# Softmax rows normalised on GpSimd ahead of the transposes; a mixture of experts whose gates are read from PSUM

**Profile.** One profiled execution on the slowest core, in us unless ns is written; L12 is line 12 of the kernel. 1 busy time (PEld: TensorE's weight loads), 2 busy tenths in 40 slices (PEclk: granted clock), 3 DMA queues, 4 the chain that ended last, 5 costly groups with the idle time before them and its releaser, 6 DMA issues. The chain is left out here.

```text
span 2281.8 us, 54429 instructions
## 1 busy us (share of the span) xinstructions
PE 2071.9 (91%) x22556; PEld 1710.5 (75%) x22556; DVE 1443.4 (63%) x3140; ACT 1042.5 (46%) x2044; POOL 512.0 (22%) x530
## 2 busy tenths in 40 slices
PE   6999999999999999778888659999999999948884
PEld 4777777777777777567777559999999999947763
DVE  6666666666666666268998845555555545526885
ACT  3666565666656566134454323342443433314442
POOL 1000000000000000024444322434324333325542
PEclk9999999999999999899999869999999999979996
DMA  7001020100101001302110040000220000020000
GB/s 256 15 10 52 11 95 10 54 30 32 45 17 45 12 11 39 120 30 68 48 39 19 10 163 8 16 12 21 72 67 30 17 16 30 12 99 32 10 11 19
DMA packets 59989, 97.15 MB, mean 43 GB/s; under 512 B 7720, under 2 KB 50480, under 8 KB 57392
## 3 DMA queue, kind: packets, MB, share of 16 engines
q1 hardware_dynamic: 54048, 74.08, 10.0%
q10 hardware_dynamic: 5696, 19.59, 2.2%
HBM read 70.45 MB, written 23.20 MB: 41 GB/s over the span
## 5 line engine op out<-in xcount | busy, mean ns | idle before, releaser
L734 DVE CUSTOM_DVE_ANT_0 a_sm<-psum,a_strip 128x1024 f32<-128x1024 f32 x256 | 311.7, 1218 | 33.0 <-PE psum L577 33.0
L662 ACT ACTIVATE a_sm<-a_sm,a_mn 128x1024 f32<-128x1024 f32 x256 | 293.4, 1146 | 29.4 <-DVE a_mn L734 29.3
L667 ACT ACTIVATE a_pT<-psum 128x512 f32<-128x512 f32 x256 | 152.9, 597 | 302.5 <-PE psum L590 302.5
L590 PEld LDWEIGHTS psum<-ident,a_sm 128*128 128x128 f32 x2048 | 219.8, 141 | 83.6 <-issue 57.5
L590 PE MATMUL psum<-ident,a_sm 128*128 128x128 f32 x2048 | 280.0, 280 | 1.1 <-ACT a_pT L667 1.0
L741 DVE COPY a_pT<-psum 128x512 f32<-128x512 f32 x256 | 176.3, 689 | 131.7 <-PE psum L590 131.7
L605 PE MATMUL psum<-a_pT,a_V 128*64 128x256 f32 x2048 | 249.0, 385 | 1.3 <-DVE a_o L752 1.3
L1143 POOL TENSOR_TENSOR b_x_in<-b_x_in,b_bo_a 128x512 f32<-128x512 f32 x8 | 10.2, 1280 | 910.6 <-POOLq L528 910.6
L605 PEld LDWEIGHTS psum<-a_pT,a_V 128*64 128x64 f32 x2048 | 135.7, 136 | 77.8 <-issue 22.1
L1656 ACT ACTIVATE g_val<-psum 128x512 f32<-128x512 f32 x64 | 38.2, 597 | 220.1 <-PE psum L1567 220.0
L577 PE MATMUL psum<-a_KH,a_QH 64*128 64x512 f32 x512 | 114.6, 443 | 2.5 <-DVE a_mn L734 2.5
(11 more groups left out here) (314 smaller groups left out, 4347.8 us busy)
## 6 DMA issues: line engine op xcount, KB each, us to landing
a_strip<-table SPq DMA_DIRECT2D x16, 960.0 KB, 6.6
oT<-a_o SPq DMA_DIRECT2D x64, 128.0 KB, 1.9
b_oT_in<-oT SPq DMA_DIRECT2D x8, 1024.0 KB, 5.5
a_raw<-in_a_wqkv SPq DMA_DIRECT2D x7, 384.0 KB, 3.4
s_x<-in_x_rev SPq DMA_DIRECT2D x4, 512.0 KB, 7.7
vb<-s_zero SPq DMA_DIRECT2D x8, 256.0 KB, 2.9
b_x_in<-in_x SPq DMA_DIRECT2D x8, 256.0 KB, 5.6
b_vb_in<-vb SPq DMA_DIRECT2D x8, 256.0 KB, 5.5
```

The costliest lines, as they stand in the source:

```text
L590: last = pe.transpose(psum[:, 4 + j, k * P:(k + 1) * P], sm[:, st % RING, kt * P:(kt + 1) * P], ident[:, :])
L662: a.activation(sm[:, st % RING, :], sm[:, st % RING, :], ACT.Exp, scale=-1.0, bias=mn[:, at:at + 1], accum_out=rsum[:, at:at + 1]).then_in ...
L667: a.activation(probs(st, 0), psum[:, 4, :].rearrange("p (k q) -> p k q", k=4), ACT.Copy).then_inc(sig("pT_act"), 1)
L734: v.tensor_tensor_reduce(out=sm[:, st % RING, :], in0=scores_banks(hl).rearrange("p c n -> p (c n)"), in1=strip[:, pair % 2, hl, qt * P:qt ...
```

**Starting point.**

| what | value |
|---|---|
| median of 3 runs | 2289.02 us (2284.88 to 2291.69) |
| profiled execution, its own time | 2283.67 us |
| span of the profiled execution | 2281.8 us |
| busy in the span: TensorE, VectorE, ScalarE, GpSimd | 2071.9, 1443.4, 1042.5, 512.0 us |
| 55 to 928 us (self-attention): TensorE, VectorE, ScalarE, GpSimd | 869.06, 562.74, 531.07, 0.00 us |
| 1100 to 1330 us (mixture): TensorE, VectorE, ScalarE, GpSimd | 175.03, 192.39, 94.50, 89.83 us |
| granted TensorE clock in those two stretches | 1.00, 0.91 of full speed |

**Reference program.**

```python
# self-attention, 16 heads
dots = jnp.einsum('bhid,bhjd->bhij', q, k) * scale + _rel_bias(rel_emb, n)[None]
attn = jax.nn.softmax(dots, axis=-1)
out = jnp.einsum('bhij,bhjd->bhid', attn, v)
...
# cross-attention (q from x, k and v from the context, 4 windows)
q = (x @ Wq).reshape(B, NQ, H, DH).transpose(0, 2, 1, 3)
return out @ Wo + bo
...
# mixture
p1 = jnp.einsum('bsh,eoh->bseo', nf, mlp1_weight) + mlp1_bias
g = jnp.minimum(p1[..., 0::2], LIMIT)
lin = jnp.clip(p1[..., 1::2], -LIMIT, LIMIT)
act = g * jax.nn.sigmoid(ALPHA * g) * (lin + 1.0)
p2 = jnp.einsum('bsei,ehi->bseh', act, mlp2_weight) + mlp2_bias
combined = jnp.einsum('bseh,bse->bsh', p2, combine)
```

**Change tried.** In the self-attention the inverse of each row sum is taken per head tile, and GpSimd multiplies the exponentials by it in SBUF before TensorE turns them. The four matmuls that spread the inverses are gone, and ScalarE copies the finished product out of PSUM alone.

In the mixture ScalarE reads the gate half of the first matmul from PSUM, with the bias in the activation; the limit of 7 is applied behind the activation. The bias of the linear half is added by a matmul of full height against a table of picks, so VectorE clips that half in one operation. The query and output projections of the cross-attention are done as three fp32r passes with weights and columns split into a high and a low part, not as fp32. The exponential of the gating weights takes the place of two sigmoids. The last step has a list of its own on TensorE, ScalarE and VectorE, and some entries of the ScalarE and GpSimd lists change places. The core of the diff:

```diff
                 def transposed(n, hl):
                     st = 2 * n + hl
-                    pe.wait_ge(sig("exps"), st + 1)
+                    pe.wait_ge(sig("scaled"), st + 1)
...
-                            pe.matmul(bank_o[rows, 0:GQ], V[:, b, kt, rows], pT[:, g % 2, hl, kt, :],
-                                      start=kt == 0, stop=kt == KT - 1)
+                            last = pe.matmul(bank_o[rows, 0:GQ], V[:, b, kt, rows], pT[:, g % 2, hl, kt, :],
+                                             start=kt == 0, stop=kt == KT - 1)
                     if half:
-                        pe.wait_ge(sig("inverse"), g + 1)
-                        for t in range(2):
-                            for hl in range(2):
-                                at = (4 * g + 2 * t + hl) % SUMS
-                                last = pe.matmul(bank_o[hl * DH:(hl + 1) * DH, GQ + t * P:GQ + (t + 1) * P],
-                                                 rsum[:, at:at + 1].broadcast_to([P, DH]), ident[:, :], start=True, stop=True)
                         last.then_inc(sig("o_ps"), 1)
...
-                def spread_inverse(g):
+                def stored(g):
                     a.wait_ge(sig("o_ps"), g + 1)
-                    if g:
-                        a.wait_ge(sig("o_out"), g)
-                    a.activation(inv[:, :], bank_o[:, GQ:2 * GQ], ACT.Copy).then_inc(sig("inv_out"), 1)
+                    if g >= 2:
+                        a.wait_ge(sig(f"st{g % 2}"), 16 * (g // 2))
+                    a.activation(o[:, g % 2, :], bank_o[:, 0:GQ], ACT.Copy).then_inc(sig("o_out"), 1)
...
+                def scaled(st):
+                    at = st % SUMS
+                    g.wait_ge(sig("inverse"), st + 1)
+                    g.tensor_tensor(sm[:, st % RING, :], sm[:, st % RING, :], rsum[:, at:at + 1].broadcast_to([P, T]),
+                                    ALU.mult).then_inc(sig("scaled"), 1)
+
+                for st in range(2 * NI):
+                    scaled(st)
+                    if st == 2:
+                        for signals in old:
+                            signals.zero(g)
...
-                def inverted(g):
-                    v.wait_ge(sig("exps"), 4 * (g + 1))
-                    part = rsum[:, 4 * g % SUMS:4 * g % SUMS + 4]
-                    v.reciprocal(part, part).then_inc(sig("inverse"), 1)
-
-                def normed(g):
-                    v.wait_ge(sig("inv_out"), g + 1)
-                    if g >= 2:
-                        v.wait_ge(sig(f"st{g % 2}"), 16 * (g // 2))
-                    v.tensor_tensor(o[:, g % 2, :], bank_o[:, 0:GQ], inv[:, :], ALU.mult).then_inc(sig("o_out"), 1)
+                def inverted(st):
+                    v.wait_ge(sig("exps"), st + 1)
+                    at = st % SUMS
+                    v.reciprocal(rsum[:, at:at + 1], rsum[:, at:at + 1]).then_inc(sig("inverse"), 1)
...
+                inverted(0)
                 for n in range(NI):
-                    if n % 2 == 0 and n > 2:
-                        normed(n // 2 - 2)
+                    inverted(2 * n + 1)
                     if n and NU + n - 1 < len(units):
                         project(NU + n - 1)
                     if n + 1 < NI:
...
                     emptied(2 * n)
...
                     if n + 1 < NI:
                         biased(2 * n + 3)
+                        inverted(2 * n + 2)
...
+                        split_projected(pe, sig, banks, "bq", s, bwq2, hT, 4)
...
+                        split_rows(pe, sig, banks, "by", s, bo, bwo2, 4)
...
-                    for part in range(2):
-                        bank = banks.take(pe, "m1", 2 * (s * E0 + e) + part)
+                    pe.wait_ge(sig("ones"), 4)
+                    pe.wait_ge(sig("br_out"), 1)
+                    for part, stage in enumerate(("ug", "ul")):
+                        bank = banks.take(pe, stage, s * E0 + e)
                         for m in range(KC):
                             at = e * 2 * I0 + part * I0 + m * P
+                            half = bank[:, m * CP:(m + 1) * CP]
                             for k in range(KC):
-                                last = pe.matmul(bank[:, m * CP:(m + 1) * CP], w1[:, k, at:at + P], nT[:, s % 2, k, :],
-                                                 start=k == 0, stop=k == KC - 1)
-                        last.then_inc(sig("m1_ps"), 1)
+                                last = pe.matmul(half, w1[:, k, at:at + P], nT[:, s % 2, k, :],
+                                                 start=k == 0, stop=part == 0 and k == KC - 1)
+                            if part:
+                                last = pe.matmul(half, b1r[:, :], pick[:, e * KC + m, :], start=False, stop=True)
+                        last.then_inc(sig(f"{stage}_ps"), 1)
...
                 def gated(s, e):
                     n = s * E0 + e
-                    a.wait_ge(sig("m_gate"), n + 1)
+                    a.wait_ge(sig("ug_ps"), n + 1)
                     if n >= ER:
                         a.wait_ge(sig("m_act"), n - ER + 1)
-                    a.activation(gs[:, n % ER, :, :], gate[:, n % ER, :, :], ACT.Gelu_apprx_sigmoid).then_inc(sig("m_gs"), 1)
+                    for m in range(KC):
+                        last = a.activation(gs[:, n % ER, m, :], banks("ug", n)[:, m * CP:(m + 1) * CP],
+                                            ACT.Gelu_apprx_sigmoid, bias=b1[:, e, m:m + 1])
+                    last.then_inc(sig("ug_out"), 1)
...
-                        top_two_sigmoids(a, sig, "m", two, p)
+                        top_two_act(a, sig, "m", two, p)
+                    if back:
+                        high(q, 4)
...
+                        low(q, 1)
                     if front:
                         norm_rstd(g, sig, "bn", s, bn, mhalf)
-                    if back:
-                        low(q, 1)
...
+                def low_part(i):
+                    name, raw, both = split[i]
+                    v.wait_ge(sig("w_hi"), i + 1)
+                    v.tensor_tensor(both[:, 1, :, :], raw[:, :, :], both[:, 0, :, :].bitcast(F32), ALU.subtract).then_inc(sig("w_lo"), 1)
+
+                def low_columns(s):
+                    v.wait_ge(sig("bT_hi"), s + 1)
+                    if s:
+                        v.wait_ge(sig("bq_ps"), 2 * s)
+                    v.tensor_tensor(hT[:, 1, :, :], halves(banks("bT", s)), hT[:, 0, :, :].bitcast(F32),
+                                    ALU.subtract).then_inc(sig("bT_out"), 1)
+
+                def low_outputs(s):
+                    for u in range(2):
+                        v.wait_ge(sig("bv_hi"), 2 * s + u + 1)
+                        if s:
+                            v.wait_ge(sig("by_ps"), s)
+                        v.tensor_tensor(bo[:, 1, 2 * u:2 * u + 2, :], halves(banks("bv", 2 * s + u)),
+                                        bo[:, 0, 2 * u:2 * u + 2, :].bitcast(F32), ALU.subtract).then_inc(sig("bv_out"), 1)
+
                 def clipped(s, e):
                     n = s * E0 + e
-                    v.wait_ge(sig("m1_ps"), 2 * n + 1)
+                    v.wait_ge(sig("ul_ps"), n + 1)
                     if n >= ER:
-                        v.wait_ge(sig("m_gs"), n - ER + 1)
                         v.wait_ge(sig("m_act"), n - ER + 1)
-                    for m in range(KC):
-                        last = v.tensor_scalar(gate[:, n % ER, m, :], banks("m1", 2 * n)[:, m * CP:(m + 1) * CP],
-                                               b1[:, e, 0, m:m + 1], LIMIT, ALU.add, ALU.min)
-                    last.then_inc(sig("m_gate"), 1)
-                    v.wait_ge(sig("m1_ps"), 2 * n + 2)
-                    for m in range(KC):
-                        last = v.tensor_scalar(lin[:, n % ER, m, :], banks("m1", 2 * n + 1)[:, m * CP:(m + 1) * CP],
-                                               b1[:, e, 1, m:m + 1], LIMIT + 1.0, ALU.add, ALU.min)
-                    last.then_inc(sig("m1_out"), 2)
+                    v.tensor_scalar(lin[:, n % ER, :, :], halves(banks("ul", n)), LIMIT + 1.0, 1.0 - LIMIT,
+                                    ALU.min, ALU.max).then_inc(sig("ul_out"), 1)
 
                 def activated(s, e):
                     n = s * E0 + e
-                    v.wait_ge(sig("m_gs"), n + 1)
-                    v.wait_ge(sig("m1_out"), 2 * (n + 1))
+                    v.wait_ge(sig("ug_out"), n + 1)
+                    v.wait_ge(sig("ul_out"), n + 1)
                     if n >= 2:
                         v.wait_ge(sig("m_lo"), n - 1)
-                    v.scalar_tensor_tensor(act[:, e % 2, :, :], lin[:, n % ER, :, :], 1.0 - LIMIT, gs[:, n % ER, :, :],
-                                           ALU.max, ALU.mult).then_inc(sig("m_act"), 1)
+                    v.scalar_tensor_tensor(act[:, e % 2, :, :], gs[:, n % ER, :, :], LIMIT / (1.0 + math.exp(-ALPHA * LIMIT)),
```

(119 more changed lines are left out.)

23 lines of the change are left out of this document (5 added, 18 removed).

**Forecast.** The prediction took TensorE to bound the self-attention and VectorE the mixture, with TensorE next. Gains of 38 us and 32 us summed to 70 us, giving 2219 us, 8 times in 10 between 2198 and 2252 us.

**After the run.** The edit saved 2.5% of the run time.

| kernel | median of its runs | against the kernel before |
|---|---|---|
| before | 2287.62 us (2284.88 to 2291.69, 4 runs) | |
| after | 2232.86 us (2229.74 to 2234.53, 4 runs) | ratio 0.9753, 95% interval 0.9735 to 0.9772 |

The change takes 54.8 us away, 2.5%. The forecast was 2219 us, a gain of 70 us. Where the 53.8 us between the two profiled spans lie is read from four marks in each trace: the last copy of a self-attention output, the last mixture output, the first statistics of the context stage behind the two group attentions, and the end.

A forecast was written before the change was run, and what follows sets the result against it.

The forecast's parts named there:

- TensorE sets the self-attention, and taking matmuls off its list shortens it: Self-attention, 128 score tiles of about 7 us: TensorE busy nearly without a gap, GpSimd idle; 38 us counted after deductions.
- 0.75 us of TensorE's list goes: Self-attention: removing the four matmuls that spread the inverse sums saves 0.75 us once in two tiles, 64 times, 48 us.
- The multiply fits between the exponential and the turning: Self-attention: GpSimd's added multiply, estimated at 2.5 us, barely fits 2.8 to 3.6 us left for reciprocal, multiply and hand-over.
- the 4 us for the first fill: Start of the self-attention: 4 us deducted from the 42 us counted there, for the first fill.
- the 6 us held back for a tight fit: Self-attention: because the multiply barely fits, 42 us counted instead of the 48 us of removed TensorE work.
- VectorE bounds the mixture, and TensorE becomes the limit: Mixture: VectorE fullest at 45.02 of 50 us; 9.7 us a step saved, 2.7 given back, then TensorE limits.
- 4 us for each of six full steps: Mixture: each of six full steps of about 41 us becomes 4 us shorter.
- 6 and 8 us for the two draining ones: Mixture: the two draining steps become 6 and 8 us shorter.
- 6 us at the start: Start of the mixture: building picks and low halves costs 6 us, deducted from its gain, leaving 32 us.
- The split projections were said to pay for the bias matmuls, leaving TensorE level: Mixture: two bias matmuls per expert cost TensorE what the split projections save, so its work stays level.
- The slow way, GpSimd and VectorE blocking each other until a multiply takes 4 us: Self-attention: 256 multiplies need 1024 us against 873, 151 us more; end near 2408 us; chance of any slower result 0.04.

**Why the forecast held in direction and put the gain 15 us too high.**

The measured time, 2232.86 us, lies in the forecast range of 2198 to 2252 us, above the 2219 us named. Two causes carry the 54.8 us. The matmuls that spread the inverse sums have left TensorE's list in the self-attention: with that half of the change alone the kernel took 2260.66 us, 24 us less than before. And VectorE has less to do in the mixture: cross-attention and mixture went from 392.8 to 370.9 us, and with VectorE operations put back that bring 5.2 of the 6.6 us a full step of removed VectorE time, 18.1 of these 21.9 us were lost.

That the total is off by only 15 us owes something to chance. About 5 of the 54.8 us lie in stages that the change didn't touch; the two stages that it did touch gave 48.3 us in the profiles, where 70 us were forecast. And in the self-attention a term that was 20 us too large was half made up by 9 us held back for things that cost nothing or little.

**TensorE sets the self-attention, and taking matmuls off its list shortens it: right.** The change in the self-attention alone took 24 us off, and in the profile of the whole change the last output of this stage comes 26.4 us earlier, at 901.7 us for 928.1 us.

**"0.75 us of TensorE's list goes" in every second tile: this is the step that failed, by size.** A group of two tiles took 13.42 us before (82.7 to 928.1 us for 63 groups) and 12.98 us after, 0.44 us less. The forecast took the distance from the first of the removed weight loads to the next turning, 0.75 us, for their price. A part of it is a pause that comes back without them. The kernel before shows it in its other tiles, which had no such matmuls; its weight loads, from the timeline:

```profile
509.71 1.49 PEld L605 LDWEIGHTS psum<-a_pT,a_V 128*64 128x64 f32 x16 [0.16 <-issue]
511.59 0.53 PEld L590 LDWEIGHTS psum<-ident,a_sm 128*128 128x128 f32 x5 [0.39 <-ACT a_sm L662]
```

From the values (the multiplications with V) to the turning 1.88 us here, and 2.32 us in the tiles with the four matmuls (502.35 to 504.67 us): 0.44 us, the measured gain, could be read before the change. The name behind the arrow is no cause: the tile turned there had its exponential by 507.00 us, 4.6 us earlier. With two of the four matmuls put back the pause fell from 0.38 to 0.17 us and a group grew by 0.22 us. So the pause belongs to TensorE and depends on what ran last, 256 columns or 128. Both stand where the loaded piece changes from 128x64 to 128x128; from the turning to a projection, both of 128x128, the loads of the changed kernel run on (506.11 us and 0.86 us of turning, the projection from 506.94 us). The Trainium skill, TensorEngine Tiling (Array Packing), Key Properties, says that a change of the tiling mode drains TensorE; the pauses of 0.38 and 0.17 us agree.

**The multiply fits between the exponential and the turning: right, with more room than said.** It was put at 2.5 us and took 1.89 us. With it left out a group took 12.97 us for 12.98 us. Of the 4 us for the first fill 1.1 us were seen (first output at 83.8 for 82.7 us; some 2 us over all kernels with and without the multiply), and the 6 us held back for a tight fit weren't needed. With 0.44 us for each of the 64 groups, 28 us, less 1.1 us for the fill, this half comes to 27 us, and 26.4 us were measured where 38 us had been forecast.

**VectorE bounds the mixture, and TensorE becomes the limit: the first is shown for the full steps, the second argued.** This is the second cause of the measured gain. VectorE's relief was put at 7.0 us a step (9.7 less 2.7) and measured 6.6 us. With VectorE operations put back that bring 5.2 us of it again, a full step grew from 37.9 to 40.0 us, against 40.7 us before, and 18.1 of the 21.9 us that the stage had won were lost. Whether VectorE's time counts because its list is full (37.2 of 40.7 us before) or because it stands in the chain of each expert is not told apart: the operations put back lengthen both. For TensorE there is its share: with 6.6 us less on VectorE a full step fell only from 40.7 to 37.9 us, and TensorE is busy for 36.5 us of it. Reading the gates from PSUM, the bias matmul and the new order of the lists weren't tried by themselves.

**"4 us for each of six full steps": too much.** Five of them, between the first output and the sixth, gave 15.2 us (205.0 to 189.9 us), 3.0 us each. The forecast counted on a TensorE list that leaves room for 4 us; its 36.1 us of busy time in the old step leave at most 4.6 us, and 1.4 us of waits stay.

**"6 and 8 us for the two draining ones", the steps at the end in which the pipeline empties: 2.3 and 9.9 us.** The first of them went from 39.6 to 37.2 us; no engine is busy for more than 27.1 us of it after the change, and the granted clock is 0.78. Yet it isn't free of VectorE: with the VectorE operations put back it took 40.7 us, more than before the change, though VectorE was busy for 30.6 us of it and for 32.4 us before. What sets this step stays open. The last, which the change gave a list of its own on three engines, went from 33.9 to 24.0 us, the largest gain of any step, with the clock at 0.98 for 0.80. With the VectorE operations put back it took 27.9 us, at a clock of 0.81. So 3.9 of its 9.9 us came back with 4.3 of the 6.6 us that VectorE had been relieved of in it. By proportion, an estimate, some 4 us of the gain belong to the new lists or the shorter chain, which no run separates.

**"6 us at the start": somewhat more.** From the end of the self-attention to the first mixture output it took 119.8 us for 114.4 us, with one of the faster full steps in it, so the start costs about 8 us. Among VectorE's operations there is the making of the picks, the table by which the bias matmul chooses its row; from the timeline of after:

```profile
943.30 2.22 DVE L1420 CAST b_pick<-ident 128x4096 bf16<-128x4096 f32 x1
...
946.56 3.47 DVE L1423 MEMSET b_pick<- 1x4096 bf16 x1 [0.80 <-issue]
```

The picks take up 6.7 us of VectorE's list, waits included, and the writing of one single row the most of it. That they are what the start costs was not tried alone.

**The split projections were said to pay for the bias matmuls, leaving TensorE level: right for its busy time** (36.12 and 36.47 us a step), but with the projections back in fp32 the kernel took 2233.10 us (2230.68 to 2235.07), as much as with the split (2229.74 to 2234.53). In a full step TensorE's busy time fell by 0.68 us with the split and its waits grew by 0.63 us. They neither help nor hurt.

**The slow way, GpSimd and VectorE blocking each other until a multiply takes 4 us: didn't happen.** The multiplies of the changed kernel (ns: least, median, most; first and last start):

```profile
L716 POOL TENSOR_TENSOR a_sm<-a_sm,a_rsum x256: 1892/1894/1898, 56.1 to 893.5; 128x1024 f32<-128x1024 f32 x128
```

None of the 256 was held up.

Left open is about 5 us of the measured 54.8 us: the stages behind the mixture, whose code is the same, took 960.9 us in the profile before and 951.1 to 957.3 us in those of seven other kernels, and single runs of the kernel before lay up to 16 us apart.

**What to carry to other kernels.**

Price a piece of TensorE's list by the difference between a stretch with it and the same stretch without it, if the loop has both, and not by the distance to the next instruction: a pause at a change of tile shape stays when the piece goes. Work can be moved to an idle engine ahead of a bound one even if it is large (485 us here for 26 us of gain), if each piece ends before its reader comes round in its list. When the fullest engine is relieved, cap the gain by the next one: length of the step less its busy time, and then some of the waits. And when operations are put back to test a cause, compare the time that they bring with the net time that the change removed: half of the operations were 80% of the relief here.

**What the runs showed of the hardware.**

A GpSimd multiply of 128x1024 by one column spread over the row took 1894 ns, less than two of its subtractions of 128x512 with two full operands (1277 ns each).

GpSimd's multiplies left most of VectorE's operations alone: the one that adds the strip from SBUF to scores in PSUM took 1219 ns with them and 1218 ns without, the copies from PSUM 689 ns in both. The one with two inputs in SBUF didn't get off so well; the subtraction of 128x768 for the weights' low half (times in ns, least, median, most), before and after:

```profile
L773 DVE TENSOR_TENSOR a_W<-a_raw,a_W x7: 926/928/929, 81.1 to 740.6; 128x768 fp32r<-128x768 f32 x7
```

```profile
L769 DVE TENSOR_TENSOR a_W<-a_raw,a_W x7: 1406/1410/1417, 82.5 to 720.5; 128x768 fp32r<-128x768 f32 x7
```

It waits for part of a multiply, 0.48 us each time. The Trainium skill, SBUF — State Buffer, "SBUF: two separate sides", says that VectorE with two SBUF inputs and a GpSimd operation that reads SBUF share one pair of ports as an exclusive lock; the trace agrees, and in the round looked at the multiply had started first (506.55 us, the subtraction 507.85 us) and kept its length.

The mixture shows the same. VectorE's product of the gates and the linear half, 128x512 with both inputs in SBUF, took 683 ns in the mean, before the change, where GpSimd was idle at its start (42 of 64), and 1292 ns where it began during a GpSimd operation (22 of 64). One of each in the kernel before, from the timeline:

```profile
1118.74 1.27 POOL L1138 TENSOR_TENSOR b_act_lo<-b_act,b_act_hi 128x512 fp32r<-128x512 f32 x1 [1.79 <-ACT b_act_hi L1069]
1119.05 1.51 DVE L1214 SCALAR_TENSOR_TENSOR b_act<-b_lin,b_gs 128x512 f32<-128x512 f32 x1
...
1131.16 0.68 DVE L1214 SCALAR_TENSOR_TENSOR b_act<-b_lin,b_gs 128x512 f32<-128x512 f32 x1
```

After the change it was 684 ns (39) and 1021 ns (25). These waits count as busy time in the rows: 13.4 us of VectorE's busy time in the mixture before, 8.4 us after, so a part of its relief is not work that went but waits that shrank.
